# Cross-attention block with gated FFN: the first phase put in another order

## The edit

The first two context tiles come in one load, the other loads of the context follow in two pieces. The four quantisation scalars are loaded as one number each, to four partitions, spread along the row by VectorE and turned to all partitions by one TensorE transpose. ScalarE makes the high part of the first value weights and VectorE the low part (before: VectorE and GpSimd). Rows of c2 are loaded 14 to a partition, and the transposed pieces are written with a stride. A Sqrt without use stands at the head of ScalarE's list. In `layer_norm(0)` VectorE does the work of one context tile between the variance and the wait for the root; `root(0)`, `root(1)`, the key weights' high parts and the copies to `c2_rep` have other places in ScalarE's list.

```diff
-CTX_LOADS = ((0, 1), (1, 2), (2, 4), (4, 8))
+CTX_LOADS = ((0, 2), (2, 4), (4, 8))
...
         def c2_piece(i):
-            at, n = 512 * i, min(512, INTER - 512 * i)
-            return c2_stack[:, at:at + n], n
+            at, n = 4 * i, min(4, NR - 4 * i)
+            return c2_stack[:, :].rearrange("s (p i) -> s i p", i=NR)[:, at:at + n, :], n
...
-            sp.dma_start(c2_raw[:, :, :], c2_in.rearrange("(i p) r -> p i r", p=P)).then_inc(ld_c2, 16)
+            sp.dma_start(c2_raw[:, :, :], c2_in.rearrange("(p i) r -> p i r", p=P)).then_inc(ld_c2, 16)
...
@@ gpsimd
-            for kk in range(KD):
-                value_weights_low(0, kk)
             pool.wait_ge(scales_ready, 1)
...
@@ tensor
             setup_job("ctx", 0)
+            setup_job("ctx", 1)
+            pe.wait_ge(scal_spread, 1)
+            nc.tensor.transpose(bank[4][:, 0:4], scal_rows[:, :], ident[0:4, 0:4]).then_inc(scal_turned, 1)
             for i in range(NM):
-                if i + 1 < NM:
+                if 1 <= i < NM - 1:
                     setup_job("ctx", i + 1)
...
@@ scalar
             for i, src in enumerate((s1_in, s2_in, z1_in, z2_in)):
-                act.dma_start(scal[:, i:i + 1], src.rearrange("(a n) -> a n", a=1).to_broadcast([P, 1])).then_inc(ld_scal, 16)
+                act.dma_start(scal_in[i:i + 1, :], src.rearrange("(a n) -> a n", a=1)).then_inc(ld_scal, 16)
+
+            act.wait_ge(dve_step, 1)
+            nc.scalar.activation(unread[:, :], unread[:, :], ACT.Sqrt)
...
             context_high(0)
             context_high(1)
+            value_weights_high(0)
             evacuate("v", 0, 0)
-            context_high(2)
-            key_weights_high(0)
-            evacuate("v", 0, 1)
-            context_high(3)
-            root(0)
-            key_weights_high(1)
-            for i in range(2, NM - 2):
+            for i in range(1, NM - 2):
+                context_high(i + 1)
                 evacuate("v", 0, i)
-                context_high(i + 2)
+                if i == 2:
+                    root(0)
+                if i in (3, 4):
+                    key_weights_high(i - 3)
+            context_high(NM - 1)
             evacuate("v", 0, NM - 2)
             setup_done("bias")
-            evacuate("v", 0, NM - 1)
-            value_weights_high()
-            c1_high()
             act.wait_ge(rep_clear, 2)
             act.wait_ge(ld_c2, 16)
             for r in range(4):
                 nc.scalar.copy(c2_rep[:, :, r, 0:RANK], c2_raw[:, :, :]).then_inc(c2_spread, 1)
+            evacuate("v", 0, NM - 1)
+            value_weights_high(1)
+            c1_high()
...
             evacuate("k", 3, 1)
+            root(1)
             key_weights_high(4)
             evacuate("v", 1, 0)
             key_weights_high(5)
             evacuate("v", 1, 1)
             evacuate("v", 1, 2)
-            root(1)
             x_high(0)
...
@@ vector
-            value_weights_high(0)
-            value_weights_high(1)
+            dve.wait_ge(ld_scal, 64)
+            nc.vector.tensor_copy(scal_rows[:, :], scal_in[:, 0:1].to_broadcast([4, P])).then_inc(scal_spread, 1)
             context_low(0)
-            value_weights_high(2)
-            value_weights_high(3)
             context_low(1)
-            dve.wait_ge(ld_scal, 64)
+            dve.wait_ge(scal_turned, 1)
+            link(nc.vector.tensor_copy(scal[:, :], bank[4][:, 0:4]))
+            for kk in range(KD):
+                value_weights_low(kk)
...
+            context_low(2)
+            v_low(0)
             dve.wait_ge(ld_x[0], 16)
             tile_moments(0)
             tile_moments(1)
-            context_low(2)
-            v_low(0)
+            context_low(3)
+            v_low(1)
             dve.wait_ge(ld_x[1], 16)
             tile_moments(2)
             tile_moments(3)
-            context_low(3)
-            v_low(1)
-            layer_norm(0)
-            context_low(4)
-            v_low(2)
-            x_scale()
+
+            def next_context():
+                context_low(4)
+                v_low(2)
+
+            layer_norm(0, meanwhile=next_context)
             context_low(5)
             v_low(3)
-            x_clip()
+            x_scale()
             context_low(6)
             v_low(4)
-            x_round()
+            x_clip()
             context_low(7)
             v_low(5)
+            x_round()
```

More of the change, by code:

```diff
@@ L53 @@
 KV_SPLIT = NM + BATCH
-CTX_LOADS = ((0, 1), (1, 2), (2, 4), (4, 8))
+CTX_LOADS = ((0, 2), (2, 4), (4, 8))
 LAST_DOWN = ((0, 1, 2), (3,))
-C2_PIECES = -(-INTER // 512)
+NR = INTER // P
+C2_PIECES = -(-NR // 4)
 def xattn_ffn_kernel(nc: bass.Bass, x_in, ctx_in, s1_in, z1_in, s2_in, z2_in, c1_in, c2_in, w1_in, w2_in,
@@ L87, in xattn_ffn_kernel @@
         scal = sbuf("scal", [P, 4], F32)
+        scal_in = sbuf("scal_in", [4, 1], F32)
         unread = sbuf("unread", [P, 1], F32)
@@ L139, in xattn_ffn_kernel @@
         c1T = work_pair(98, 100, "c1T", [P, KD, P])
+        scal_rows = work(102, "scal_rows", [4, P], F32)
         c2_rep = at(kst_at, "c2_rep", [P, INTER // P, 4, 32], F32)
@@ L203, in xattn_ffn_kernel @@
         wv_hi, wv_lo, wk_hi, wk_lo = sem("wv_hi"), sem("wv_lo"), sem("wk_hi"), sem("wk_lo")
+        wv_lo_next = sem("wv_lo_next")
         kv_made, kv_read, kv_low = sem("kv_made"), sem("kv_read"), sem("kv_low")
         ks_hi, ks_lo, vs_hi, vs_lo = sem("ks_hi"), sem("ks_lo"), sem("vs_hi"), sem("vs_lo")
+        scal_spread, scal_turned = sem("scal_spread"), sem("scal_turned")
         scales_ready, ctx_scaled, ctx_clipped, x_quant, ctx_quant = (
@@ L287, in c2_piece, with turned_rows @@
         def c2_piece(i):
-            at, n = 512 * i, min(512, INTER - 512 * i)
-            return c2_stack[:, at:at + n], n
+            at, n = 4 * i, min(4, NR - 4 * i)
+            return c2_stack[:, :].rearrange("s (p i) -> s i p", i=NR)[:, at:at + n, :], n
+        def turned_rows(n, rows):
+            return setup_bank(n)[:, 0:rows * P].rearrange("s (i p) -> s i p", p=P)
         def hidden(b):
@@ L317, in _ @@
             ctx_tiles(2)
-            ctx_tiles(3)
             sp.dma_start(wk_raw[:, :, :], wkv_cols[:, :, 0:512]).then_inc(ld_wk, 16)
@@ L333, in _ @@
             sp.dma_start(wk_raw[:, :, :], wkv_cols[:, :, 512:1024]).then_inc(ld_wk, 16)
-            sp.wait_ge(wv_lo, 2 * KD)
+            sp.wait_ge(wv_lo_next, KD)
             sp.dma_start(w1_raw[:, :, :], w1_rows[0]).then_inc(ld_w1, 16)
@@ L396, in _, with value_weights_low @@
                            allow_small_or_imprecise_dtypes=True).then_inc(pool_const, 1)
-            def value_weights_low(half, kk):
-                pool.wait_ge(wv_hi, KD * half + kk + 1)
-                nc.gpsimd.tensor_tensor(wv[1][:, kk, :], wv_raw[:, kk, :], wv[0][:, kk, :], ALU.subtract).then_inc(wv_lo, 1)
+            def value_weights_low(kk):
+                pool.wait_ge(wv_hi, KD + kk + 1)
+                nc.gpsimd.tensor_tensor(wv[1][:, kk, :], wv_raw[:, kk, :], wv[0][:, kk, :], ALU.subtract).then_inc(wv_lo_next, 1)
             def key_weights_low(g):
@@ L418, in _ @@
             for kk in range(KD):
-                value_weights_low(1, kk)
+                value_weights_low(kk)
             for g in range(2, 6):
@@ L543, in project @@
                         elif kk == 0:
-                            pe.wait_ge(wv_lo, 2 * KD)
+                            pe.wait_ge(wv_lo_next, KD)
                         ins = mm3(kv_bank(n), lambda s: ctxT[s][:, kk, i * P:(i + 1) * P], lambda s: wv[s][:, kk, :],
@@ L934, in context_high, with value_weights_high @@
                                setup_bank(i).rearrange("p (k n) -> p k n", k=KD)).then_inc(ctx_hi, 1)
-            def value_weights_high():
-                act.wait_ge(kv_made, NM)
-                act.wait_ge(ld_wv_next, 16)
+            def value_weights_high(half):
                 for kk in range(KD):
+                    if half == 0:
+                        act.wait_ge(ld_wv[kk], 16)
+                    elif kk == 0:
+                        act.wait_ge(kv_made, NM)
+                        act.wait_ge(ld_wv_next, 16)
                     nc.scalar.copy(wv[0][:, kk, :], wv_raw[:, kk, :]).then_inc(wv_hi, 1)
@@ L993, in c2_high @@
                 act.wait_ge(setup_made, n + 1)
-                hi, width = c2_piece(i)
-                nc.scalar.copy(hi, setup_bank(n)[:, 0:width]).then_inc(c2_hi, 1)
+                hi, rows = c2_piece(i)
+                nc.scalar.copy(hi, turned_rows(n, rows)).then_inc(c2_hi, 1)
             def x_high(n):
@@ L1253, in tile_moments, with layer_norm @@
                 note(nc.vector.bn_aggr(moments[:, t, :], stats[:, t, :]))
-            def layer_norm(n, tiles=range(TT), between=None):
+            def layer_norm(n, tiles=range(TT), between=None, meanwhile=None):
                 at = slice(tiles[0], tiles[-1] + 1)
@@ L1259, in layer_norm @@
```

(13 more changed lines are left out.)

## The program it belongs to

```python
def fake_quant(x, scale, zp):
    q = jnp.clip(jnp.round(x / scale + zp), 0, 255)
    return (q - zp) * scale

x = x + fake_quant(layernorm(x), s1, z1) @ fake_quant(ctx, s2, z2)      # x 2x256x512, ctx 2x512x512

xf = layernorm(x)                                                      # sparse FFN
inter = xf @ c1.T @ c2.T                                               # c1 16x512, c2 1792x16
idx = argmax of each block of 32 columns of inter
x = x + relu(xf . w1[idx]) @ w2[idx]

q = layernorm(x) @ Wq + bq                                             # 32 heads of 128
k, v = split(ctx @ Wkv + bkv)                                          # 8 key and 8 value groups of 128
x = x + softmax(q k.T / sqrt(128)) v @ Wo + bo

x = x + top-1 routed low-rank FFN(layernorm(x))
```

## Baseline

| | us |
|---|---|
| median of 3 runs (range) | 669.82 (669.63 to 671.09) |
| the profiled execution: time / span | 669.72 / 667.8 |
| TensorE (PE) matmul busy | 636.4 (95%) |
| VectorE (DVE) busy | 420.9 (63%) |
| ScalarE (ACT) busy | 336.5 (50%) |
| GpSimd (POOL) busy | 298.9 (45%) |
| mean granted TensorE clock | 0.99 |

### Its profile

How to read it: one execution, slowest core, us unless ns; L and a number is a source line. 1 busy time by engine, 2 the same in 40 slices (tenths; PEclk the granted TensorE clock), 3 DMA queues, 4 the chain that set the end, 5 groups by cost and what they waited for, 6 DMA issues and landing times.

```text
span 667.8 us, 9808 instructions
## 1 busy us (share of the span) xinstructions
PE 636.4 (95%) x3115; PEld 513.1 (77%) x3115; DVE 420.9 (63%) x925; ACT 336.5 (50%) x696; POOL 298.9 (45%) x264
## 2 busy tenths in 40 slices
PE   4799989999999979999999999999999999999997
PEld 3676768788887857888788788788788788788774
DVE  4755434567876568458458548638647737747855
ACT  1454423332332378458548638638737746745831
POOL 5332101121113458448448629628727826833800
PEclk9899989999999979999999999999999999999999
DMA  7401102132110110101011012021012011000301
GB/s 268 141 1 65 62 1 64 53 106 94 63 63 1 63 63 1 33 33 63 0 63 63 0 63 63 0 63 63 0 63 63 0 63 63 0 0 20 76 1 64
DMA packets 24469, 33.84 MB, mean 51 GB/s; under 512 B 8201, under 2 KB 8249, under 8 KB 24449
## 3 DMA queue, kind: packets, MB, share of 16 engines
q1 hardware_dynamic: 23872, 33.59, 15.5%
q10 hardware_dynamic: 576, 0.00, 0.0%
HBM read 32.53 MB, written 1.05 MB: 50 GB/s over the span
## 4 chain that ended last, share of the span: by engine, by line
PE 64%; issue 14%; DVE 6%; ACT 6%; POOL 5%; DMA 2%; SPq 1%; POOLq 0%; DVEq 0%; ACTq 0%
PE bank L298 18%; PE bank L300 18%; PE bank L299 17%; PE bank L755 6%; POOL prob L445 3%; DMA wk_raw<-in_L_xattn_Wkv_dram 2%; ACT prob L1131 2%; POOL wq_lo L436 2%; ACT probT_hi L1140 1%; ACT wo_hi L1110 1%; PE bank L571 1%; DVE probT_lo L1519 1%; DVE o_lo L1530 1%; DVE neg_max L1507 1%; POOL x L479 1%
## 5 line engine op out<-in xcount | busy, mean ns | idle before, releaser
L445 POOL TENSOR_TENSOR prob<-prob,exp_inv 128x512 f32<-128x512 f32 x128 | 133.1, 1041 | 95.1 <-DVE exp_inv L1514 94.5
L1131 ACT ACTIVATE prob<-bank,neg_bias 128x512 f32<-128x512 f32 x128 | 88.8, 694 | 70.1 <-DVE neg_bias L1509 69.4
L1519 DVE TENSOR_TENSOR probT_lo<-bank,probT_hi 128x512 fp32r<-128x512 f32 x128 | 87.8, 686 | 19.0 <-ACT probT_hi L1140 16.7
L1507 DVE TENSOR_REDUCE neg_max<-bank 128x1 f32<-128x512 f32 x128 | 87.7, 685 | 2.5
L1140 ACT CAST probT_hi<-bank 128x512 fp32r<-128x512 f32 x128 | 75.1, 587 | 19.0 <-PE bank L755 17.5
L755 PEld LDWEIGHTS bank<-ident,prob 128*128 128x128 f32 x512 | 64.1, 143 | 24.3 <-POOL prob L445 8.5
L755 PE MATMUL bank<-ident,prob 128*128 128x128 f32 x512 | 78.4, 276 | 4.5 <-POOL prob L445 3.7
L298 PE MATMUL bank<-probT_hi,v_hi 128*128 128x512 f32 x128 | 57.7, 451 | 3.3 <-DVE probT_lo L1519 3.3
L1501 DVE SCALAR_TENSOR_TENSOR q_lo<-bank,bias_q,q_hi 128x512 fp32r<-128x512 f32 x32 | 24.1, 752 | 55.7 <-ACT q_hi L1116 55.7
L425 POOL TENSOR_TENSOR w_lo<-w_raw,w_hi 128x1024 fp32r<-128x1024 f32 x7 | 16.7, 2387 | 87.4 <-ACT w_hi L1076 87.4
L1116 ACT ACTIVATE q_hi<-bank,bias_q 128x512 fp32r<-128x512 f32 x32 | 22.0, 688 | 62.4 <-PE bank L300 50.7
(11 more groups left out here) (194 smaller groups left out, 1420.0 us busy)
## 6 DMA issues: line engine op xcount, KB each, us to landing
wq_raw<-in_L_xattn_Wq_dram SPq DMA_DIRECT2D x32, 256.0 KB, 3.2
wo_raw<-in_L_xattn_Wo_dram SPq DMA_DIRECT2D x32, 256.0 KB, 3.1
w_raw<-in_L_ffn_w_dram SPq DMA_DIRECT2D x7, 512.0 KB, 3.5
w_raw<-in_L_ffn_w2t_dram SPq DMA_DIRECT2D x7, 512.0 KB, 3.4
wk_raw<-in_L_xattn_Wkv_dram SPq DMA_DIRECT2D x2, 1024.0 KB, 9.4
wv_raw<-in_L_xattn_Wkv_dram SPq DMA_DIRECT2D x4, 256.0 KB, 6.4
x<-in_x_dram SPq DMA_DIRECT2D x2, 512.0 KB, 8.6
ctx_raw<-in_ctx_dram SPq DMA_DIRECT2D x1, 1024.0 KB, 11.3
```

What stands on the lines that cost most here:

```text
L445: nc.gpsimd.tensor_tensor(prob[:, u % 4, :], prob[:, u % 4, :], exp_inv[:, u:u + 1].to_broadcast([P, CTX]), ALU.mult).then_inc(prob_made, 1)
L1131: nc.scalar.activation(prob[:, u % 4, :], s_bank(u), ACT.Exp, bias=neg_bias[:, u:u + 1], scale=SCALE, accum_out=exp_sum[:, u:u + 1]).then_ ...
L1507: nc.vector.tensor_reduce(neg_max[:, u:u + 1], s_bank(u), AX_X, ALU.max, negate=True).then_inc(nb_made, 1)
L1519: nc.vector.tensor_tensor(probT[quad % 2][1][:, :, j * P:(j + 1) * P], bank[2 + u % 2][:, :].rearrange("p (m n) -> p m n", m=MT), probT[qu ...
```

## Timing with the edit

New time over old: 0.9855, so faster.

| | before | after |
|---|---|---|
| median (range) | 670.16 us (669.63 to 671.09) | 660.38 us (657.95 to 661.02) |
| ratio, 95% interval | | 0.9855 (0.9829 to 0.988) |
| profiled execution, time / span | 669.72 / 667.8 | 661.02 / 659.2 |

The account below looks back on a forecast made before the run. TensorE was taken to bound the first phase, its idle time and the slow matmuls after it being what could be gained. 4.5 (root) + 4.0 (pause) + 1.7 (start) = 10.2 us, so 660.0 us, between 656.5 and 664.5.

Parts of the forecast that it names:

- the root: Second layer norm's root moved up: TensorE's 2.4 us wait for xn and 15 slow transposes after it go, 4.5 us.
- the pause: Value projections: tile 4's work no longer behind layer_norm(0); 3.4 us wait and eight slow matmuls, 4.0 of 5.0 us counted.
- the start: First value projection: tile 1 comes with the first tile, then value weights' parts and scalars set the start; 1.7 us, estimated.
- The stage of the c2 jobs: Copies to c2_rep, chain through ctx_raw to the c2 stack, and c2 layout: no gain, counted 0.
- The copies to c2_rep: Copies moved up, TensorE's 1.3 us wait for them reappears two jobs later at the c2 stack; counted 0.
- The c2 layout: Strided writes of the c2 stack: counted 0; in the slower case they lengthen the chain by more than root(1) gives.
- That a gain in this phase reaches the end whole: After the first phase TensorE is busy throughout, so a gain there should reach the kernel's end whole.

## Afterwards

### Why the prediction came out as it did

The forecast was 660.0 us (656.5 to 664.5); the kernel took 660.38. That the number is so near is in part luck. The three gains that were counted, 4.5 us for the root, 4.0 for the pause and 1.7 for the start, came to 4.8, 4.5 and 2.7 by TensorE's starts in the profiled executions, 12.0 us in place of 10.2. The stage of the c2 jobs, counted 0, gained 0.9 us and lost 3.2. And the reason given for the second gain was wrong.

**The main cause.** Entries at two places in ScalarE's one list stood too early or too late. One was the high part of the first two key weights, which waits for a load that lands at about 20.4 us. The other was the root of the second layer norm, whose input was ready at 78.1 us and which ran at 85.5 us. Moving these alone (the first two key weights and the root) in the kernel before gave 659.17 us against 668.30, ratio 0.9846 (0.981 to 0.9882), where the whole change has 0.9855 (0.9829 to 0.988).

The early key weights did harm in two ways. They held up ScalarE: it was idle for 2.8 us before that cast, the last 0.9 of them with a value projection finished and waiting to be evacuated, and behind that stood the high part of context tile 3. By the Trainium skill, page "PSUM — Partial Sum Buffer", section "Engine vs sequencer instructions", ScalarE's queue is strict FIFO; the trace agrees. And they set off GpSimd's subtraction for the low parts just when VectorE worked on the first layer norm: two steps of it took 1.23 and 1.22 us instead of 0.17. By the traces the first made up some 1.3 us of TensorE's wait of 3.4 us and the second some 2.2. No run separates the two, since one move takes both away.

**The early root: mechanism right, term right within the noise.** The prediction counted 4.5 us, a wait of 2.4 us and slow transposes. The starts on either side show 4.8 us. With the root alone put back in the changed kernel (664.88 us) it lost 0.0092 of the time, about 6 us, with 3 to 9 us left open by the intervals; the trace shows 5.1 us, since besides the transposes some five matmuls behind them ran at 0.43 us.

**The pause in the value projections: size about right, step wrong.** The prediction said that 4.0 us would come because the work on context tile 4 no longer stood behind the first layer norm. The pause did go, with 4.5 us between the landmarks on either side. (Behind the old pause the prediction read eight slow matmuls; there are seven, 1.5 us.) But with that work put back behind the norm the kernel took 658.86 us, ratio 0.9844. TensorE's wait there was 1.2 us, 0.8 more than in the changed kernel, and the times do not show even that. In the kernel before with only the key weights and the root moved, where that work still stands behind the norm, the wait of 3.4 us is gone as well. So that step was not needed; whether it would have shortened the old pause with the key weights left early, no run shows. When the key weights went back to their early places as well the pause returned, 4.7 us in two waits, and the kernel took 667.47 us, ratio 0.9968 (0.995 to 0.9985).

The step that failed was to read the last link of a wait, v_lo behind the norm, as its cause. Further up the chain of waits of the kernel before stood 13.85 us of "DMA wk_raw", then ScalarE. The prediction named the key weights only as something that might slow VectorE through GpSimd and cost part of the gain. That effect was already there in the kernel before, 2.1 us in two short steps of the norm, and it was a large part of what the change took away.

By the Trainium skill, page "Advanced Engine Details and Errata", section "VectorE Performance Modes", GpSimd and VectorE share VectorE's second port and can block each other. The trace has rows that fit: the norm's steps of four elements took 0.16 to 0.17 us with GpSimd idle, and 1.24 us beside its subtraction of 1.3 us with the key weights put early, until that subtraction ended.

**The start: term too small, and worth little by itself.** The prediction counted 1.7 us; the first projection came 2.7 us sooner. But with the joint load of the first two tiles alone the start came 1.4 us sooner and the kernel hardly moved, 667.97 us, ratio 0.9989 (0.9966 to 1.0012), since TensorE then waited longer, 4.2 us instead of 3.4, for the same late work. With the key weights moved 1.9 of the 2.7 us are still there at the first key projection, by the starts in the changed kernel and in the one with the two moves alone; how much reaches the end, no run here isolates.

**The copies to c2_rep: right in that they give nothing.** The prediction said that the wait of 1.3 us would reappear two jobs later. It did: TensorE gained 0.9 us at the copies and then waited 1.7 us for the c2 stack. With the copies put back the kernel took 659.54 us, ratio 0.9857, the same.

**The c2 layout: counted 0, and it costs.** Writing the c2 stack with a stride of 14 elements made a piece of 128x512 on ScalarE take 1.07 us instead of 0.58, and on VectorE, which also reads it with the stride, 1.08 instead of 0.73. TensorE waits 0.7 us longer for it. With the old layout the kernel took 657.67 us, ratio 0.9826 (0.9795 to 0.9858); the interval overlaps that of the change, so only the 0.7 us of the trace are shown. By the Trainium skill, page "SBUF — State Buffer", section "Door 1: The DMA port swizzle", elements that fall in different lines of 16 bytes are accessed more slowly; here each element lies 56 bytes from the last, and the trace agrees.

**What the prediction left out: the clock behind the c2 wait.** In the profiled execution of the changed kernel eight matmuls behind that wait ran at 0.43 us, the lower of the two levels (1.2 GHz), 1.6 us lost. With tile 4's work put back behind the norm the same waits stood there, and the clock stayed at 1.00 from 40 to 60 us. With the 0.7 us of the c2 layout and the 0.9 us of the copies' wait that came back, this is why 3.2 us of the 8.1 gained until then were lost again. What decides whether the clock falls there stays open.

**That a gain in this phase reaches the end whole: nearly.** TensorE is 9.7 us ahead at its first product with the c2 stack, at 99 us; at the end of the two profiled executions 8.6 us are left. Its wait for prob, early in the attention, is 4.6 us instead of 3.7.

### What to carry to other kernels

When an engine waits, follow the chain of waits back to the first link that is a load or an idle engine, and ask what else stands in that engine's list behind the link; the last link names only who was late in the end. An operation that waits for a load belongs in an in-order list at the place where the load has surely landed; ask also which other engine it sets off, and what that engine's work then runs beside. A short operation that another engine's chain hangs on belongs where its input is ready. Judge each part of a mixed change by the stage that it acts in: here two moves in one list made the gain, while the other parts together added nothing that the times show. With the old c2 layout they came to 657.67 us against 659.17 for the two moves alone, ratios 0.9826 and 0.9846, whose intervals overlap.

### What the runs showed of the hardware that was not expected

- Steps of VectorE's norm on 128x4 elements that met a GpSimd subtraction of 128x512 took until the subtraction ended. In the kernel before two of them, from 24.22 and 25.48 us, took 1.23 and 1.22 us beside two subtractions from 24.15 to 26.68 us; with the subtractions behind the norm they took 0.16 and 0.17 us.
- A write of 128x512 from PSUM to SBUF with each element 56 bytes from the last cost ScalarE 1.8 times (1.07 us against 0.58) and VectorE, which also read the SBUF side so, 1.5 times (1.08 against 0.73) the contiguous one.
- Behind the same wait of 1.7 us and one of 0.4 us TensorE's clock fell in some kernels' profiled executions (0.86 in the window of the changed kernel, 0.87 with the root put back) and held in another (1.00 with tile 4's work put back).
- In the kernel before with the first two context tiles in one load, that load was there for TensorE at 6.53 us; in the changed kernel, where the four scalars are loaded as single numbers and no longer as 128 copies each, a load of the same size was there at 4.23 us. No run changed the scalars alone, so that they are the cause is an inference.
